# Convolution stage of a linear-attention layer: k and v put out in groups of four phases, products in float32 on four 32-column tiles

### What is the reference?

```python
qkv = jnp.einsum('bchw,oc->bohw', x, w_qkv)
dw = conv_general_dilated(qkv, w_dw, (1, 1), [(2, 2), (2, 2)], feature_group_count=3 * TD)
agg = jnp.einsum('bgihw,goi->bgohw', dw.reshape(B, G, 8, H, W), w_pw.reshape(G, 8, 8)).reshape(B, 3 * TD, H, W)
t = jnp.concatenate([qkv, agg], axis=1).reshape(B, h2, 24, H * W)
q, k, v = relu(t[:, :, :8]), relu(t[:, :, 8:16]), t[:, :, 16:]
v = jnp.concatenate([v, ones], axis=2)
vk = jnp.einsum('bhen,bhdn->bhed', v, k)
out = jnp.einsum('bhed,bhdn->bhen', vk, q)
out = out[:, :, :-1] / (out[:, :, -1:] + EPS)
y = jnp.einsum('bchw,oc->bohw', out, w_proj)      # then batch norm
return x + y
```

### What does the change do?

The 128 output rows of the k and v convolution are put in the order (4 groups of four phases) x (8 channels) x (4 phases) by placing the bands so; each band quadrant of k and v is written by four instructions instead of one. The transposed units are copied in float32, unsplit: even ones by ScalarE, odd ones by VectorE. A product is made per group of phases: 32 weight columns, 33 moving columns (32 and a column of ones that gives the sum of k), in float32, with group c written to output rows 32c to 32c+31. The products of two image pairs (32 matmuls) stand together at slots 13, 15, 17 and 19. The mask has 4 columns instead of 16, the sum over k on VectorE is gone, and the helper masks of phase 0 are made by sums on VectorE instead of selections on GpSimd.

```diff
         def quadrants(jj):
...
-                    yield 2 * a + b, w[:, :, us, ws]
+                    n, taps = 2 * a + b, w[:, :, us, ws]
+                    if jj == 2:
+                        yield bh[jj][:, n], bl[jj][:, n], taps
+                        continue
+                    for y in range(2):
+                        hi, lo = (v[jj][:, n].rearrange("p o y x -> p (o y x)").rearrange(
+                            "p (g c o y x) -> p g c o y x", g=2, c=2, o=DIM, y=2)[:, y].rearrange("p c o y x -> p o y c x")
+                            for v in (bh, bl))
+                        for v in range(2):
+                            yield hi[:, :, v], lo[:, :, v], taps[:, :, 2 * y + v].rearrange("p o (c x) -> p o c x", c=2)
...
-                    for n, taps in quadrants(jj):
-                        last = nc.gpsimd.tensor_tensor(bl[jj][:, n], taps, bh[jj][:, n].bitcast(F32),
-                                                       ALU.subtract)
+                    for hi, lo, taps in quadrants(jj):
+                        last = nc.gpsimd.tensor_tensor(lo, taps, hi.bitcast(F32), ALU.subtract)
...
-                    for n, taps in quadrants(jj):
-                        last = nc.vector.tensor_copy(bh[jj][:, n], taps)
+                    for hi, lo, taps in quadrants(jj):
+                        last = nc.vector.tensor_copy(hi, taps)
...
-                def unit_lo(h, u):
...
-                    nc.vector.tensor_tensor(lo, src, hi.bitcast(F32), ALU.subtract).then_inc(s_tl, 1)
-
-                def ksum(h, pair):
...
+                def odd_unit(h, u):
...
+                    nc.vector.tensor_copy(dst, src).then_inc(s_tr[1], 1)
...
-                def unit_hi(h, u):
+                def even_unit(h, u):
...
+                    nc.scalar.activation(dst, src, ACT.Copy).then_inc(s_tr[0], 1)
...
-                def vk(h, pair):
...
-                    for b in range(2):
-                        out = ps_vk[pair % 2][:, b * 2 * P:(b + 1) * 2 * P]
-                        for t in range(2):
-
-                            v = vt[:, pair % 2, 2 * b + t]
-                            nc.tensor.matmul(out, kth[:, pair, 2 * b + t], v.rearrange("p l n -> p (l n)"),
-                                             start=(t == 0), stop=False)
-                            last = nc.tensor.matmul(out[:, P:], ktl[:, pair, 2 * b + t], v[:, 1],
-                                                    start=False, stop=(t == 1))
+                def vk(h, j):
+
+                    for i in range(2):
+                        pe.wait_ge(s_tr[i], h * NPAIR + NPAIR // 2 + j + 2)
+                    pe.wait_ge(s_g, h * JOINT + j + 1)
+                    for p in range(2):
+                        pair = 2 * j + p
+                        for b in range(2):
+                            at = (2 * p + b) * (G32 + 1)
+                            for t in range(2):
+                                for c in range(4):
+                                    last = nc.tensor.matmul(ps_vk[j % 2][c * G32:(c + 1) * G32, at:at + G32 + 1],
+                                                            kT[:, pair, 2 * b + t, c * G32:(c + 1) * G32],
+                                                            vT[:, pair % VRING, 2 * b + t, c],
+                                                            start=(t == 0), stop=(t == 1))
                     last.then_inc(s_vk, 1)
```

More of the change, by code:

```diff
@@ L100, in phase0_weights @@
         spread_f = m.sb("spread_f", [P, 2, P])
+        dims = m.sb("dims", [P, 4 * DIM])
+        dim8 = m.sb("dim8", [P, DIM])
         ps = [m.ps(f"ps0_{i}") for i in range(4)]
@@ L111, in phase0_weights @@
         s_wp = m.sem("p0_wp_scaled")
+        s_dim = m.sem("p0_dim_sums")
         s_sp = m.sem("p0_spread_step")
@@ L170, in _ @@
                 nc.vector.memset(keep["eps"][:], EPS).then_inc(s_v, 1)
+                dve.wait_ge(s_mask, 3)
+                nc.vector.tensor_reduce(keep["planemask"][:], keep["ident"][:].rearrange("p (m s) -> p s m", s=4),
+                                        AX_X, ALU.add)
+                nc.vector.tensor_reduce(dims[:], keep["ident"][:].rearrange("p (m s) -> p m s", s=4),
+                                        AX_X, ALU.add).then_inc(s_dim, 1)
+                dve.wait_ge(s_dim, 1)
+                nc.vector.tensor_reduce(dim8[:], dims[:].rearrange("p (c d) -> p d c", d=DIM),
+                                        AX_X, ALU.add).then_inc(s_dim, 1)
+                dve.wait_ge(s_dim, 2)
+                nc.vector.tensor_copy(keep["dimsel"][:].rearrange("p (h d) -> p h d", d=DIM),
+                                      dim8[:].rearrange("p (h d) -> p h d", h=1).broadcast_to([P, HT, DIM]))
                 dve.wait_ge(s_b, 64)
@@ L207, in _ @@
             def _(pool):
-                for n, (t, value) in enumerate((("ident", 0.0), ("headmask", 1.0), ("planemask", 0.0),
-                                                ("dimsel", 0.0))):
+                for n, (t, value) in enumerate((("ident", 0.0), ("headmask", 1.0))):
                     nc.gpsimd.memset(keep[t][:], value).then_inc(s_mask, 1)
-                pool.wait_ge(s_mask, 4)
+                pool.wait_ge(s_mask, 2)
                 sel = nc.gpsimd.affine_select
@@ L218, in _ @@
                     pattern=[[-DIM, HT]], channel_multiplier=1).then_inc(s_mask, 1)
[L220 to L224, removed]
+                pool.wait_ge(s_mask, 4)
                 sel(out=keep["headmask"][:], in_=keep["headmask"][:], compare_op=ALU.is_ge, fill=0.0,
                     base=DIM - 1, pattern=[[DIM, HT]], channel_multiplier=-1).then_inc(s_mask, 1)
[L228 to L233, removed]
+                pool.wait_ge(s_mask, 5)
                 nc.gpsimd.memset(spread_f[:], 0.0).then_inc(s_sp, 1)
@@ L245, in _ @@
                 pe.wait_ge(s_w, 16 * (PARTS * KT + 1))
-                pe.wait_ge(s_mask, 5)
+                pe.wait_ge(s_mask, 3)
                 for n, job in enumerate(jobs):
@@ L598, in kept @@
         "ident": m.sb("ident", [P, P]), "headmask": m.sb("headmask", [P, HT]),
-        "planemask": m.sb("planemask", [P, NPL]), "dimsel": m.sb("dimsel", [P, P]),
+        "planemask": m.sb("planemask", [P, 4]), "dimsel": m.sb("dimsel", [P, P]),
         "bn_bias": m.sb("bn_bias", [P, KT]), "eps": m.sb("eps", [P, 1]), "spread": m.sb("spread", [P, 2, P], F32R),
@@ L611, in phase2_agg @@
     NPAIR = n_batch // 2
+    G32 = 4 * DIM
+    VRING = 4
+    JOINT = NPAIR // 2
     SLOTS = PARTS * NPAIR
@@ L617, in phase2_agg @@
     PART = (1, 2, 0)
+    PRODUCT = [NPAIR + 5 + 2 * j for j in range(JOINT)]
+    COLLECT = [s + 1 for s in PRODUCT]
     assert n_batch % CH == 0 and SLOTS % RING == 0 and CHUNKS % RING == 0
@@ L628, in phase2_agg @@
         qf = [m.sb(f"q_agg{i}", [P, 2, PLANE]) for i in range(2)]
[L629 to L632, removed]
+        kT = m.sb("kt_agg", [P, NPAIR, 4, P])
+        vT = m.sb("vt_agg", [P, VRING, 4, 4, G32 + 1])
+        vk_m = m.sb("vkb_m", [P, 2, 4, DIM, 4])
         ps_c = [m.ps(f"ps_conv{i}") for i in range(RING)]
@@ L645, in phase2_agg @@
         s_tp = m.sem("agg_transposed")
-        s_th = m.sem("agg_hi_made")
-        s_tl = m.sem("agg_lo_made")
+        s_one = m.sem("ones_set")
+        s_tr = [m.sem("even_unit_read"), m.sem("odd_unit_read")]
         s_vk = m.sem("vkb_made")
         s_g = m.sem("vkb_read")
-        s_ks = m.sem("ksum_made")
         s_qst = [m.sem(f"q_agg{i}_stored") for i in range(2)]
@@ L735, in body @@
                                 band_lo(h + 1, jj)
+                nc.gpsimd.memset(vT[:, :, :, :, G32:].rearrange("p r a c n -> p (r a c) n"), 1.0).then_inc(s_one, 1)
                 pool.sem_inc(s_gl, 2 * RING)
@@ L757, in band_hi @@
                     dve.wait_ge(s_win[jj], h * (16 * DIM) + 16 * DIM)
-                    for n, taps in quadrants(jj):
-                        last = nc.vector.tensor_copy(bh[jj][:, n], taps)
+                    for hi, lo, taps in quadrants(jj):
+                        last = nc.vector.tensor_copy(hi, taps)
                     last.then_inc(s_bhi, 1)
-                def unit_lo(h, u):
+                def odd_unit(h, u):
                     pair = u % NPAIR
-                    dve.wait_ge(s_th, h * UNITS + u + 1)
-                    src = ps_t[u % 2][:].rearrange("p (a n) -> p a n", n=P)
+                    dve.wait_ge(s_tp, h * UNITS + u + 3)
+                    src = ps_t[1][:].rearrange("p (a c n) -> p a c n", a=4, c=4)
@@ L767, in unit_lo @@
                     if u < NPAIR:
-                        hi, lo = kth[:, pair], ktl[:, pair]
-                    else:
-                        hi, lo = vt[:, pair % 2, :, 1], vt[:, pair % 2, :, 0]
-                    nc.vector.tensor_tensor(lo, src, hi.bitcast(F32), ALU.subtract).then_inc(s_tl, 1)
-                def ksum(h, pair):
[L775 to L778, removed]
@@ L780, in collect @@
-                def collect(h, pair):
```

(73 more changed lines are left out.)

### What does the profiler show before the change?

The page is one execution under the profiler, slowest core; times in us unless marked ns, Lnnn a source line. Parts: engine busy times, 40 slices in busy tenths (PEclk is TensorE's granted clock), DMA queues, the critical chain, the costliest instruction groups (busy, mean ns, idle before and its releaser), DMA issues. The chain is left out here.

```text
span 5424.3 us, 92334 instructions
## 1 busy us (share of the span) xinstructions
PE 5196.6 (96%) x27988; PEld 4225.6 (78%) x27988; DVE 3296.3 (61%) x5653; ACT 2863.4 (53%) x4486; POOL 2455.3 (45%) x1832
## 2 busy tenths in 40 slices
PE   6999999999998999999999999999999989999998
PEld 5888888788887888888888888888888866666666
DVE  5544445445454555655655655655655578888887
ACT  4544544544553555555555555555555544454554
POOL 2211311311221555555555555555555546666666
PEclk9999999999999999999999999999999999999999
DMA  5555454554544444444444444444444357767765
GB/s 213 222 228 215 205 233 195 219 233 199 217 188 178 127 129 132 123 133 134 120 133 135 119 137 131 122 135 134 120 139 127 118 208 273 271 255 277 268 255 194
DMA packets 390193, 975.19 MB, mean 180 GB/s; under 512 B 20289, under 2 KB 283297, under 8 KB 361377
## 3 DMA queue, kind: packets, MB, share of 16 engines
q1 hardware_dynamic: 318720, 905.93, 46.9%
q10 hardware_dynamic: 71424, 68.66, 3.7%
HBM read 542.94 MB, written 431.58 MB: 180 GB/s over the span
## 5 line engine op out<-in xcount | busy, mean ns | idle before, releaser
L723 POOL TENSOR_TENSOR grid_lo<-grid_in,grid_hi 128x544 fp32r<-128x544 f32 x768 | 1219.5, 1591 | 1141.7 <-ACT grid_hi L837 1141.5
L916 PE MATMUL ps_conv<-grid_hi,band_hi 128*128 128x512 f32 x3072 | 1256.0, 409 | 39.4 <-POOL grid_lo L723 39.4
L916 PE MATMUL ps_conv<-grid_hi,band_lo 128*128 128x512 f32 x3072 | 1213.4, 395 | 0.0
L916 PE MATMUL ps_conv<-grid_lo,band_hi 128*128 128x512 f32 x3072 | 1212.5, 395 | 0.0
L423 POOL TENSOR_TENSOR xl<-xraw,xh 128x1024 fp32r<-128x1024 f32 x120 | 346.8, 2941 | 1220.4 <-ACT xh L374 1220.4
L837 ACT ACTIVATE grid_hi<-grid_in 128x1088 fp32r<-128x1088 f32 x768 | 855.7, 1114 | 60.8 <-issue 51.6
L752 DVE TENSOR_TENSOR grid_lo<-grid_in,grid_hi 128x544 fp32r<-128x544 f32 x768 | 590.9, 769 | 459.0 <-ACT grid_hi L837 440.1
L916 PEld LDWEIGHTS ps_conv<-grid_hi,band_hi 128*128 128x128 f32 x3072 | 577.6, 188 | 163.6 <-issue 31.6
L531 PE MATMUL ps_qkv<-xh,wq_hi 128*128 128x512 f32 x1536 | 615.3, 401 | 82.6 <-ACT stage_v L389 59.5
L916 PEld LDWEIGHTS ps_conv<-grid_lo,band_hi 128*128 128x128 f32 x3072 | 577.2, 188 | 138.4
L916 PEld LDWEIGHTS ps_conv<-grid_hi,band_lo 128*128 128x128 f32 x3072 | 579.9, 189 | 112.2
(11 more groups left out here) (123 smaller groups left out, 9450.7 us busy)
## 6 DMA issues: line engine op xcount, KB each, us to landing
grid_in<-grid SPq DMA_DIRECT2D x384, 578.0 KB, 4.0
q_raw<-relu_q SPq DMA_DIRECT2D x80, 1024.0 KB, 9.5
grid<-stage_q SPq DMA_DIRECT2D x32, 2312.0 KB, 6.9
grid<-stage_k SPq DMA_DIRECT2D x32, 2312.0 KB, 6.9
grid<-stage_v SPq DMA_DIRECT2D x32, 2312.0 KB, 7.1
xraw<-in_x SPq DMA_DIRECT2D x32, 2048.0 KB, 10.9
relu_q<-qbuf SPq DMA_DIRECT2D x32, 2048.0 KB, 11.1
relu_q<-q_agg ACTq DMA_DIRECT2D x256, 256.0 KB, 2.3
```

Source lines behind the costliest of these rows:

```text
L723: nc.gpsimd.tensor_tensor(gl[s % RING][:, 0], columns(s, 0), gh[s % RING][:, 0].bitcast(F32), ALU.subtract).then_inc(s_gl, 1)
L916: last = nc.tensor.matmul(ps_c[s % RING][:], w, mv, start=(k == 0), stop=(k == 11))
```

### How fast was the old version?

| what | value |
| --- | --- |
| median of 3 runs | 5441.15 us (5432.11 to 5442.78) |
| the profiled execution's own time | 5426.38 us |
| its span | 5424.3 us |
| TensorE busy | 5196.6 us (96%) |
| TensorE busy from 1700 to 4400 us (phase 2 alone) | 2646.0 of 2700 us |
| VectorE, ScalarE, GpSimd busy, same stretch | 1574.7, 1519.5, 1418.7 us |
| granted TensorE clock | 0.992 |

### What was expected?

TensorE was taken to bound the convolution stage (busy 2646 of 2700 us). From 5441 us, 118 us saved on products and 25 us lost to bands gave 5348 us, range 5270 to 5440.

### Did it help?

Run time went down by 1.7%.

The changed kernel takes 5347.12 us (median of 4 runs, 5336.47 to 5358.32) where the kernel before takes 5438.42 us on the same chip (5432.11 to 5442.78): the ratio is 0.983, with a 95% interval from 0.9811 to 0.9848, 91 us less. The profiled execution spans 5334.7 us, 89.6 us less than the 5424.3 us of before.

A forecast was written before the change was run, and what follows sets the result against it.

The forecast's parts named there:

- The saving: TensorE in the convolution stage: 256 products taking 246 us become 128 blocks taking 128 us, saving about 118 us.
- The estimate of 0.03 us a matmul: Product blocks on TensorE: each short matmul takes 0.03 us, between 0.12 us and a fifteenth of it.
- The bands: Slots 8 and 16: sixteen short instructions replacing four add 2.0 us against 1.7 us of slack, losing about 25 us.
- The lighter reads: VectorE and ScalarE: unsplit units, no k sum and smaller masks are off the path and give nothing.
- The way to slower: Short bands at 0.40 us (GpSimd), 0.20 (VectorE): slots 8, 16 stall 218 us, total about 5541; chance of slower 0.15.
- Slot 16: Bands made with a product block inside the slack: next to no loss, within the 25 us for all bands.

### Why was the prediction right, and where two of its terms were wrong?

The prediction was 5348 us, from 118 us saved by TensorE and 25 us lost to stalls; measured were 5347 us. That the two agree to 1 us is luck: two terms were each wrong by some 20 us, in opposite directions, and the four runs of the changed kernel lie 22 us apart. (A head has 24 slots, one convolution each. The bands for the next head's k and v are made at slots 8 and 16, the products stand at slots 11 to 19, and all times per slot run from the start of one convolution to the next.) The main cause is the products: a block for two image pairs now costs TensorE 0.89 us where two products cost 1.84 to 1.92 before, and the slots that hold products went from 41.28 to 37.54 us a head, 120 us over 32 heads. That this reaches the end is what TensorE's being busy for 2646 of 2700 us in the stage let expect, and the slots bear it out: those without products, bands or seam kept their time (22.64 us for seven, 22.66 before).

**The saving: right in sum, and in its mechanism.** The prediction took 0.96 us a product before and 1.0 us a block after. From the slots, with 3.24 us for one with transposes and 2.79 for one without, both are about 0.93 us, so what was removed (246 us forecast, about 239 found) and what was added (128 forecast, about 119 found) were both a little too large. The estimate of 0.03 us a matmul held: 0.89 / 32 = 0.028. It rests on the four tiles running side by side. With the same 32 matmuls in the order of one tile after the other, a block took 2.03 us (1.85 us of passes and the gap of 0.18) and the kernel 5458.52 us, the same as before the change (ratio 1.0006). With float32 products on the whole 128x128 array, eight matmuls in place of thirty-two, a block took 1.79 us and the kernel 5426.20 us (ratio 0.9953). The columns go by at one pace in these two: 106 ns a pass for 128 columns on the whole array, 29 ns a pass for 33 in the order of one tile after the other. Going round the tiles a pass takes 11 ns, because passes on different tiles run at the same time. With the reads split again the slots that hold products kept 37.53 us. So neither float32, nor the smaller number of columns, nor the unsplit reads make the saving on TensorE; the tiles and their order do.

**The bands: right mechanism, term mis-sized.** The prediction had the sixteen short band instructions add 2.0 us, against 1.7 us of slack before the low grid held up behind them is needed. They added 3.1 us (7.17 instead of 4.06 us from VectorE's first to GpSimd's last): GpSimd took 4.56 us for sixteen where 3.8 was estimated, VectorE 2.53 where 2.2 was, and GpSimd began only after VectorE had ended. By the prediction's own arithmetic that is a stall of 1.4 us at slot 10, whose successor waits for the low grid behind the bands, and in the kernel before with the short bands alone it was 1.43 us. In the changed kernel it was 0.81 us, 26 us in all, as if the estimate had been right; the next paragraph says why.

**The lighter reads: this step failed.** The prediction said that the lighter work of VectorE and ScalarE (units, the transposed outputs of a slot, read unsplit; no sum over k) is off the path and gives nothing. With the reads split again (ScalarE copies every unit, VectorE subtracts after it and sums k) and all else as in the change, slot 10 lost 1.42 us instead of 0.81 and the kernel took 5390.65 us, ratio 0.9887 against 0.983. Odd units no longer pass through ScalarE, so the high grid of the slot in which the bands are made starts 0.6 us earlier, and everything behind it: VectorE's low grid, the bands, GpSimd's late low grid. An engine with spare time in the mean stood on the chain that stalls TensorE once a head. Two errors of 0.6 us a head, 20 us each, cancelled at slot 10.

**What the sum left out: the seam between heads.** The bands' cost is not all at slot 10. With the bands of k and v written by four instructions again, the kernel took 5292.16 us (ratio 0.9709), 66 us less than the change by the ratios and 42.5 us between the profiled spans: 26 us at slot 10 and, in the profiles, 17 us in the slots where one head passes into the next (the seam). There ScalarE waits for its stores of q before it can make the next high grids. The waits of ScalarE for those stores in the convolution stage, of the changed kernel, of the one with split reads, and of the one with one tile after the other, in this order:

```profile
ACT q_agg L858 <- DMA relu_q<-q_agg: 219.9, 129, 3.3
```

```profile
ACT q_agg L868 <- DMA relu_q<-q_agg: 314.9, 179, 3.5
```

```profile
ACT q_agg L858 <- DMA relu_q<-q_agg: 47.7, 30, 2.0
```

The seam (slots 22, 23, 0, 1 and 2) of these three takes 15.26, 16.65 and 14.48 us a head: more waiting, more loss. The total is not the whole measure (in the kernel before with the short bands alone it was 198.8 us, and the seam 16.29); what counts is how late ScalarE reads the last q slot of a head. Over the heads of the changed kernel that delay and the seam move together (correlation 0.96; 0.99 in the kernel before). Counted from the first convolution of the next head, it is 1.34, 2.07 and 0.75 us in these three kernels, and 2.35 us in the fourth.

One such wait in the changed kernel, in ScalarE's timeline and then in TensorE's:

```profile
3007.17 0.60 ACT L858 ACTIVATE q_agg<-ps_conv 128x512 f32<-128x512 f32 x1 [2.24 <-DMA relu_q<-q_agg]
3007.32 0.98 ACTq L864 DMA_DIRECT2D relu_q<-q_agg  x2
3008.83 1.11 ACT L845 ACTIVATE grid_hi<-grid_in 128x1088 fp32r<-128x1088 f32 x1 [1.06 <-PE ps_conv L923]
3009.85 0.58 ACT L853 ACTIVATE kv_agg<-ps_conv 128x512 f32<-128x512 f32 x1
```

```profile
3011.94 0.49 PE L923 MATMUL ps_conv<-grid_hi,band_hi 128*128 128x512 f32 x1 [1.14 <-ACT kv_agg L853]
```

The read of a q slot waits 2.24 us for a store, ScalarE then spends 0.98 us issuing two stores, the reads and grids behind it come late, and TensorE stands 1.14 us. Why a store is late shows in the trace as well: in the changed kernel a store that met no other transfer landed 2.15 us after it was issued (40 stores), and one beside a grid load 3.28 us in the median, 4.69 at the 90th percentile (151 stores). So the size of the seam seems to hang on the loads that the last stores of a head meet. What decides that is open: with the bands of k alone written whole, the stall at slot 10 went and the kernel took 5337.40 us (ratio 0.9777, 29 us less than the change), but the seam of its profiled execution was 1.04 us a head longer. No run changed the stores or the loads themselves.

**The way to slower** that the prediction named, 0.40 us for a short GpSimd instruction and 0.20 for one of VectorE, did not come: they took 0.25 to 0.29 us (4.07 to 4.56 us for sixteen) and 0.16 us. Slot 16, where it saw next to no loss, shows none in the slots behind it, although the bands there grew by more than the estimated 2.0 us: from 2.45 us (VectorE 0.63, GpSimd 1.75, a gap between) to 6.68 (2.55 and 4.06). So the slack there was larger than at slot 8; by how much, no run shows.

### What carries over to other kernels?

Small matmuls on column tiles paid here only because neighbours in TensorE's queue stood on different tiles: with the same instructions, going round the four tiles took 0.71 us a block and one tile after the other 1.85 us, which was the whole gain of 91 us. Where layout for one engine is bought with more and shorter instructions on another, add them up as a chain from its first release to the wait it ends, with the work of the engines ahead of it; a term that looks off the path by busy shares (ScalarE at 51%) can sit on that chain. And when a sum comes out right to the microsecond, look at its terms all the same: here two errors of some 20 us each had cancelled by luck.

### What did the runs show of the hardware that was not expected?

A quarter of the elements does not make a band instruction a quarter as long: at slot 8, from 128 to 32 elements, GpSimd's go from 0.57 us each (2.28 us for four) to 0.29 (0.25 at slot 16), and VectorE's from 0.43 (1.70 for four) to 0.16.

The price of VectorE's copies also goes with what GpSimd does at that moment. In the kernel before, the four copies of slot 8, which took 1.70 us from 2998.64, run beside a low grid of GpSimd; the four of slot 16, of the same shape, start after one has ended and take 0.63 us:

```profile
2998.04 1.80 POOL L723 TENSOR_TENSOR grid_lo<-grid_in,grid_hi 128x544 fp32r<-128x544 f32 x1 [1.45 <-ACT grid_hi L837]
...
3027.57 1.26 POOL L723 TENSOR_TENSOR grid_lo<-grid_in,grid_hi 128x544 fp32r<-128x544 f32 x1 [2.93 <-ACT grid_hi L837]
```

```profile
3029.33 0.63 DVE L759 CAST band_hi<-window 128x128 fp32r<-128x128 f32 x4
```

So it is for sixteen short ones in the kernel before with the short bands: 2.54 us beside GpSimd at slot 8, 1.46 us without it at slot 16. No run changed GpSimd's part alone.

A float32 matmul shows as two passes, on the whole array (16 for 8 matmuls, 106 ns each with 128 columns) as well as on the tiles (64 for 32; 29 ns each with 33 columns, one tile after the other).

TensorE's granted clock was 0.991 or 0.992 in every profiled execution here, so it has no part in the differences.
